# Second attention of a four-layer kernel: the preparation of batch 1 moved from the start into the first four steps

## Chip, cores and metric

The kernel runs on one core of a Trainium2 chip. The time is that of one execution on the device in microseconds; the number for a kernel is the median of several executions. The profile is of one execution of its own.

## What is computed

Four layers follow each other on x, of 4 batches with 512 rows of 256 numbers. Each layer adds the layer norm of what it makes of the layer norm of x:

```python
x = x + _layernorm(_L0_attn_ref(_layernorm(x), ...))   # 16 heads, rotary positions
x = x + _layernorm(_L0_ffn_ref(_layernorm(x), ...))    # 8 experts, 2 per row, capacity 640
x = x + _layernorm(_L1_attn_ref(_layernorm(x), ...))   # 16 heads, causal
x = x + _layernorm(_L1_ffn_ref(_layernorm(x), ...))    # 8 experts and a shared one
```

The change is in the third. Its reference, cut:

```python
qkv = x @ W_qkv.T
q, k, v = jnp.split(qkv, 3, axis=-1)                       # 16 heads of 16
attn = jnp.einsum('bhqd,bhkd->bhqk', q, k) * SCALE
attn = jnp.where(causal[None, None], attn, -jnp.inf)
out = jnp.einsum('bhqk,bhkd->bhqd', jax.nn.softmax(attn, axis=-1), v)
return out.transpose(0, 2, 1, 3).reshape(b, s, d) @ W_proj.T
```

## The kernel before, in words

**Stages.** Setup, first attention, experts, second attention and the dense last layer follow each other. Both attentions are written by the one function `attention_phase`; `rope` is true in the first, and the change touches only what runs where it is false. All order is written by hand: each engine has its own list of instructions, and semaphores tie them. VectorE, ScalarE (ACT), GpSimd (POOL), TensorE (PE) and SyncE (SP, which issues the loads and stores) all run the same two nested loops, over steps T and over eleven slots s, and each puts its part of a slot there.

**A step** is four heads of one batch: T = 4 b + g. TensorE writes scores with queries as rows, one unit per slot (`max_unit`, L966, three banks `ps_a`), and VectorE takes their row maxima (`unit_max`, L1277, L1283, L1288). After slot 10 VectorE splits the maxima into two parts (`split_max`, L1298, L1300), TensorE turns them (`less`, L996), ScalarE copies them under the stacked queries (L761). Then TensorE writes the scores again, turned and with the maximum taken off (`prob_unit`, L985, two banks `ps_b`, ten units, from slot 3 on, for the step before), ScalarE takes their exponentials (L906), GpSimd sets what lies behind the diagonal to zero (`causal`, L540), and one step later TensorE multiplies with the values (`pv`, L1006; all but the third part at slot 1 in `values_of_old`, which also holds `less`).

**Preparation of a batch.** The rows of the experts' result are fetched by indirect transfers (`gather`, L627, on GpSimd), weighted and summed (`combine_sum`, L1492, with statistics, L1495), normed over variance and root (`combine_variance`, L1500 to L1505; `combine_root`, L635, GpSimd), added to x (`combine_join`, L1513), measured again (`combine_stats`, L1520, variance and root as before), and the new x is normalised (`normalise`, L532, GpSimd). Then TensorE turns the rows (`yt`, L1062), ScalarE copies them (L732), and TensorE makes four projections of two halves each (`pr`, L1070). Each projection is read twice, by ScalarE for a high half (L748) and by VectorE for the rest, the low half (`lower_evac`, L1257). SyncE stores both to memory (`store_pieces`, L457, L461) and loads them again as stacked queries and keys of a step (`load_stacks`, L478). The values (`v`, L1080) are made of the same turned rows.

**What sets the order of these fills.** `misc_plan` writes down for each fill of TensorE at which (T, s) it starts and at which its result is read. They go through two banks in turn (`ps_m`, by the order of their starts), so a fill waits until the one before it in its bank has been read. For batch 1 the turned rows start in T = 0 at slots 8 and 9, the first projection at (0,10), the last at (1,10), the values at (3,6) and (3,10). The joins, statistics and variance of batch 1 run on VectorE ahead of the first step, its second root and its normalisation on GpSimd too. Batch 2's rows are fetched in T = 1, slots 0 to 3; their sums stand on VectorE at (1,5), (1,7), (1,9) and (2,0). GpSimd also subtracts parts of the last layer's weights (L707) at (2,4) and (2,6).

## Time and profile before

| | |
|---|---|
| median of 3 executions | 999.96 us |
| lowest, highest | 998.97, 1000.02 us |
| profiled execution | 1000.5 us |
| its span in the profile | 998.8 us |
| mean granted TensorE clock | 0.964 |
| TensorE, VectorE, ScalarE, GpSimd busy | 92%, 61%, 49%, 44% |
| share of the DMA queue that is issued by SyncE | 26.5% |

Times in the rows are microseconds from the span's start. The second attention's first maximum stands at 569.33 and its last steps end before 790. A matmul counts as busy from its start to its modelled end, so a full TensorE is one without idle time and not one at its peak. The granted clock is 1.0 at 2.4 GHz and 0.5 at 1.2 GHz. Text in square brackets at a row's end is idle time of that engine just before, and what ended it.

### The profile page before, as it was taken

The numbers are of one execution on the slowest core, as the hardware profiler recorded it, in microseconds if no ns is written. First come the engines' busy times: TensorE is split into PE (matmuls) and PEld (weight loads), VectorE is DVE, ScalarE is ACT, GpSimd is POOL, SyncE is SP. The second block draws the span as 40 slices with busy tenths as digits, with TensorE's granted clock in tenths as the row PEclk, the third lists the DMA queues.
The fourth block names the chain that finished last, engine by engine and source line by source line (L and its number), as shares of the span: only waits on it lengthen the run. The fifth ranks groups of instructions, "written<-read, shape, count | busy, mean of one in ns | idle before, by whom it ended". The sixth has DMA issues, their size and how long they took to land. (4 is left out here: it accounts for less than half of the span.)

```text
span 998.8 us, 16962 instructions
## 1 busy us (share of the span) xinstructions
PE 916.2 (92%) x5612; PEld 720.4 (72%) x5612; DVE 604.5 (61%) x1961; ACT 492.3 (49%) x887; POOL 439.0 (44%) x416
## 2 busy tenths in 40 slices
PE   7899999998779999999992889899999779999997
PEld 5566766765668999999992556566666468888886
DVE  6677797978643444444444778687687345363535
ACT  7266666755323443433345165667667444333332
POOL 5353444426634322322335546346353554535333
PEclk9799999999989999999996998999999999999999
DMA  5443222201225233233114673443521010202211
GB/s 197 146 175 121 87 75 96 75 28 43 85 87 175 97 111 136 96 135 136 42 42 138 206 227 93 150 153 101 175 69 33 1 54 1 96 29 89 76 43 42
DMA packets 51964, 98.88 MB, mean 99 GB/s; under 512 B 7579, under 2 KB 23835, under 8 KB 51766
## 3 DMA queue, kind: packets, MB, share of 16 engines
q1 hardware_dynamic: 48822, 89.62, 26.5%
q0 software_dynamic: 3072, 8.39, 2.6%
q8 instruction: 36, 0.59, 0.3%
q14 instruction: 34, 0.28, 0.1%
HBM read 61.63 MB, written 36.36 MB: 98 GB/s over the span
## 5 line engine op out<-in xcount | busy, mean ns | idle before, releaser
L906 ACT ACTIVATE a_probs<-a_ps_b 128x512 f32<-128x512 f32 x240 | 141.9, 602 | 69.5 <-PE a_ps_b L985 65.7
L540 POOL TENSOR_SCALAR_AFFINE_SELECT a_probs<-a_probs 128x512 f32<-128x512 f32 x128 | 80.9, 649 | 142.0 <-ACT a_probs L906 141.9
L2077 PE MATMUL exp_ps_o<-w_both,exp_h_hi 128*128 128x512 f32 x320 | 115.7, 402 | 0.0
L985 PE MATMUL a_ps_b<-a_q_st,a_k_st 104*128 104x256 f32 (+3 forms) x384 | 106.4, 340 | 5.8 <-ACT a_probs L906 3.5
L1277 DVE CUSTOM_DVE_ANT_0 a_masked_s<-a_ps_a,a_mask_f 128x512 f32<-128x512 f32 (+1 forms) x128 | 76.6, 621 | 36.1 <-PE a_ps_a L966 32.7
L1990 ACT ACTIVATE exp_h_hi<-shared 128x320 fp32r<-128x320 f32 x128 | 54.2, 439 | 88.1 <-PE shared L2060 86.7
L1277 DVE CUSTOM_DVE_ANT_0 a_masked_s<-shared,a_mask_f 128x512 f32<-128x512 f32 (+1 forms) x128 | 76.6, 620 | 32.1 <-PE shared L966 29.8
L2034 DVE SCALAR_TENSOR_TENSOR exp_h_lo<-shared,exp_h_hi 128x320 fp32r<-128x320 f32 x128 | 61.3, 490 | 56.7 <-ACT exp_h_hi L1990 52.1
L966 PE MATMUL a_ps_a<-a_k_st,a_q_st 96*128 96x512 f32 (+1 forms) x192 | 91.8, 496 | 4.2 <-DVE a_nmax L1277 4.0
L2223 POOL TENSOR_TENSOR dense_h_lo<-dense_mixed,dense_h_hi 128x512 fp32r<-128x512 f32 x40 | 53.1, 1329 | 96.3 <-ACT dense_h_hi L2288 96.3
L985 PEld LDWEIGHTS a_ps_b<-a_q_st,a_k_st 104*128 104x128 f32 x384 | 72.8, 196 | 28.8 <-ACT a_probs L906 16.2
L966 PE MATMUL shared<-a_k_st,a_q_st 96*128 96x512 f32 (+1 forms) x176 | 90.2, 521 | 3.1 <-DMA a_k_st<-scratch 3.1
L1006 PE MATMUL a_ps_pv<-a_probs,a_v 128*32 128x512 f32 (+3 forms) x1024 | 88.4, 454 | 2.7 <-POOL a_probs L540 2.7
L2079 PE MATMUL exp_ps_o<-w_both,exp_h_lo 128*128 128x256 f32 x320 | 89.7, 280 | 0.0
L2060 PE MATMUL shared<-exp_x_t_hi,w_hi 128*128 128x320 f32 x256 | 79.4, 310 | 2.6 <-DVE exp_h_lo L2034 1.4
L2060 PE MATMUL shared<-exp_x_t_lo,w_hi 128*128 128x320 f32 x256 | 79.1, 309 | 0.0
L2060 PE MATMUL shared<-exp_x_t_hi,w_lo 128*128 128x320 f32 x256 | 79.1, 309 | 0.0
L1963 POOL TENSOR_TENSOR w_both<-w_raw,w_both 128x2048 fp32r<-128x2048 f32 x8 | 37.1, 4638 | 86.7 <-ACT w_both L1980 86.7
L906 ACT ACTIVATE a_probs<-shared 128x512 f32<-128x512 f32 x80 | 48.3, 604 | 43.9 <-PE shared L985 39.6
L2077 PEld LDWEIGHTS exp_ps_o<-w_both,exp_h_hi 128*128 128x128 f32 x320 | 60.1, 188 | 12.9
L2518 DVE TENSOR_TENSOR dense_product<-dense_gated,dense_ps_u 128x512 f32<-128x512 f32 x40 | 27.5, 687 | 68.3 <-PE dense_ps_u L2308 61.0
L2288 ACT CAST dense_h_hi<-dense_mixed 128x512 fp32r<-128x512 f32 x40 | 24.8, 620 | 81.0 <-DVE dense_mixed L2537 53.2
(326 smaller groups left out, 2240.9 us busy)
## 6 DMA issues: line engine op xcount, KB each, us to landing
w_raw<-in_m_w SPq DMA_DIRECT2D x16, 1024.0 KB, 5.7
scratch<-a_hi SPq DMA_DIRECT2D x24, 512.0 KB, 3.0
dense_mix_rows<-mix_rows SPq DMA_DIRECT2D x9, 768.0 KB, 6.3
scratch<-a_lo SPq DMA_DIRECT2D x24, 256.0 KB, 3.0
a_q_st<-scratch SPq DMA_DIRECT2D x64, 96.0 KB, 2.3
a_k_st<-scratch SPq DMA_DIRECT2D x64, 96.0 KB, 2.4
exp_rows<-dispatched SPq DMA_DIRECT2D x9, 640.0 KB, 4.0
dispatched<-kept_sub SPq DMA_DIRECT2D x9, 512.0 KB, 2.8
```

Of the source, the lines that this page charges most:

```text
L540: nc.gpsimd.affine_select(out=blocks, in_=blocks, compare_op=ALU.is_ge, fill=0.0, base=0, pattern=[[0, HPG], [1, P]], channel_multiplier=- ...
L906: nc.scalar.activation(probs[:, k, :], ps_b[k % B_BANKS][:, :], ACT.Exp, scale=scale).then_inc(exps, 1)
L966: last = nc.tensor.matmul(ps[:, at:at + together * wd], q_st[t % STACKS][0:LEAD, h // PER_TILE, i * P:wd], k_st[t % STACKS][0:LEAD, h:h + ...
L985: last = nc.tensor.matmul(ps[:, at:at + wd], k_st[t % STACKS][0:TAIL, h, j * P:(j + 1) * P], q_st[t % STACKS][0:TAIL, h // PER_TILE, j * P ...
L1006: last = nc.tensor.matmul(ps_pv[h * VW:(h + 1) * VW, at:SEQ], v[:, b % 2, j, g * HPG + h, :], rhs, start=(j == 0), stop=(j == 2), skip_gro ...
L1277: nc.vector.tensor_tensor_reduce(masked_s[n % 2][:, 0:wd], ps[:, 0:wd], mask_f[:, SEQ - wd:SEQ], -1.0, -NEG, ALU.add, ALU.min, nmax[:, t % ...
L1990: nc.scalar.activation(h[0][:, f, half * HALF:(half + 1) * HALF], ps_u[n % U_BANKS][:, 0:HALF], ACT.Relu).then_inc(u_hi, 1)
L2034: nc.vector.scalar_tensor_tensor(h[1][:, f, cols], ps_u[n % U_BANKS][:, 0:HALF], 0.0, h[0][:, f, cols].bitcast(F32), ALU.max, ALU.subtract ...
L2060: last = nc.tensor.matmul(ps_u[(2 * f + half) % U_BANKS][:, 0:HALF], (w1["hi"], w1["lo"])[i][:, c, f * P:(f + 1) * P], x_t[j][:, c * CAP + ...
L2077: nc.tensor.matmul(bank[:, :], h[0][:, f, rows_at], w2["both"][:, f, :, :].rearrange("p k d -> p (k d)"), start=(f == 0), stop=False, skip ...
L2079: last = nc.tensor.matmul(bank[:, 0:D], h[1][:, f, rows_at], w2["hi"][:, f, :], start=False, stop=(f == FC - 1), skip_group_check=True)
L2223: nc.gpsimd.tensor_tensor(h[1][:, (m - 1) % H_BUFS, :], mixed[(m - 1) % 2][:, :], h[0][:, (m - 1) % H_BUFS, :].bitcast(F32), ALU.subtract) ...
```

## The change

For the second attention alone, everything of batch 1 that stood between its sums and its values is put later. On VectorE the four joins move from ahead of the first step to slots 0 and 1 of T = 1, the statistics to slots 2 and 3, the variance to slot 4. GpSimd's second root of batch 1 goes to (1,4), its four normalisations to (1,5), (1,6), (1,8) and (1,9), and batch 2's gathers from T = 1 to T = 0, so that they stand right behind the first root. The turned rows start at (2,2) and (2,4), the projections at (2,7), (2,9), (3,3) and (3,6), the values at (3,9) and (4,0). SyncE stores two of the four pieces in T = 2 and two in T = 3, with the load of the first stacks of batch 1 between them. Nothing is added to or taken from the work.

```diff
+        pr = project_order(rope)
+        if b == 1 and not rope:
+            put(("yt", b, 0), 2, 2, 2, 4)
+            put(("yt", b, 1), 2, 4, 2, 6)
+            put(("pr", b, pr[0]), 2, 7, 2, 9)
+            put(("pr", b, pr[1]), 2, 9, 3, 0)
...
+            put(("v", b, 0), 3, 9, 4, 0)
...
-                if g in (1, 2) and b + 1 < BATCH:
+                if not rope and T in (2, 3):
+                    for at in (2 * T - 4, 2 * T - 3):
+                        store_pieces(1, at)
+                elif g in (1, 2) and b + 1 < BATCH and (rope or b > 0):
...
-                combine_root(1, 1)
-                for i in range(TPB):
-                    normalise(1, i)
...
-                    if not rope and T in (1, 4) and s < TPB:
+                    if not rope and T in (0, 4) and s < TPB:
                         gather((T // 4 + 2) * TPB + s)
+                    if not rope and (T, s) == (1, 4):
+                        combine_root(1, 1)
+                    if not rope and T == 1 and s in (5, 6, 8, 9):
+                        normalise(1, (5, 6, 8, 9).index(s))
...
-                for i in range(TPB):
-                    combine_join(1, i)
-                for i in range(TPB):
-                    combine_stats(1, i)
-                combine_variance(1, 1)
...
+                    if not rope and T == 1 and s < 4:
+                        for i in (s % 2 * 2, s % 2 * 2 + 1):
+                            if s < 2:
+                                combine_join(1, i)
+                            else:
+                                combine_stats(1, i)
+                    if not rope and (T, s) == (1, 4):
+                        combine_variance(1, 1)
```

VectorE ahead of the first step, in the kernel before: from the variance of batch 1's sums to the first row maximum (the rows without a profile's name, ISA, are the maxima).

```order
L1500 BN_AGGR a1_c_moments<-a1_c_stats 128x2 x4
L1505 TENSOR_SCALAR a1_c_var<-a1_c_moments 128x4
L1513 SCALAR_TENSOR_TENSOR kept_x<-kept_sub,a1_c_inv,kept_x 128x256 x4
L1516 TENSOR_TENSOR kept_shift<-a1_c_moments,a1_c_inv 128x4
L1520 BN_STATS a1_c_stats<-kept_x 128x6 x4
L1500 BN_AGGR a1_c_moments<-a1_c_stats 128x2 x4
L1504 COPY kept_mean<-a1_c_moments 128x4
L1505 TENSOR_SCALAR a1_c_var<-a1_c_moments 128x4
L1257 TENSOR_TENSOR a1_lo0<-a1_ps_m0,a1_hi0 128x512
L1257 TENSOR_TENSOR a1_lo1<-a1_ps_m1,a1_hi1 128x512
L1277 ISA a1_masked_s0,a1_nmax<-a1_ps_a0,a1_mask_f 128x512
```

The same place in the changed kernel.

```order
L1514 BN_AGGR a1_c_moments<-a1_c_stats 128x2 x4
L1519 TENSOR_SCALAR a1_c_var<-a1_c_moments 128x4
L1271 TENSOR_TENSOR a1_lo0<-a1_ps_m0,a1_hi0 128x512
L1271 TENSOR_TENSOR a1_lo1<-a1_ps_m1,a1_hi1 128x512
L1291 ISA a1_masked_s0,a1_nmax<-a1_ps_a0,a1_mask_f 128x512
```

The four joins, the shift, the four statistics and the second variance have left the place between the first variance and the low halves.

TensorE at slots 9 and 10 of T = 2 and slot 0 of T = 3, in the kernel before: scores for the maxima (`ps_a`), scores for the probabilities (`ps_b`).

```order
L966 MATMUL a1_ps_a1<-a1_k_st2,a1_q_st2 128x512
L985 MATMUL a1_ps_b0<-a1_q_st1,a1_k_st1 128x384
L985 MATMUL a1_ps_b0<-a1_q_st1,a1_k_st1 128x128
L966 MATMUL a1_ps_a2<-a1_k_st2,a1_q_st2 128x256 x2
L970 MATMUL a1_ps_a2<-kept_mask_q,kept_identb 128x512
L985 MATMUL a1_ps_b1<-a1_q_st1,a1_k_st1 128x384
L985 MATMUL a1_ps_b1<-a1_q_st1,a1_k_st1 128x128
L966 MATMUL a1_ps_a0<-a1_k_st0,a1_q_st0 128x512
```

The same slots in the changed kernel, from the second half of the first projection (bank `ps_m0`) on.

```order
L1084 MATMUL a1_ps_m0<-a1_y_t,a1_w_qk 128x512
L1029 MATMUL a1_ps_m1<-kept_ident,a1_pv_sb 128x128 x4
L980 MATMUL a1_ps_a1<-a1_k_st2,a1_q_st2 128x512
L999 MATMUL a1_ps_b0<-a1_q_st1,a1_k_st1 128x384
L999 MATMUL a1_ps_b0<-a1_q_st1,a1_k_st1 128x128
L1084 MATMUL a1_ps_m0<-a1_y_t,a1_w_qk 128x512
L980 MATMUL a1_ps_a2<-a1_k_st2,a1_q_st2 128x256 x2
L984 MATMUL a1_ps_a2<-kept_mask_q,kept_identb 128x512
L999 MATMUL a1_ps_b1<-a1_q_st1,a1_k_st1 128x384
L999 MATMUL a1_ps_b1<-a1_q_st1,a1_k_st1 128x128
L1084 MATMUL a1_ps_m0<-a1_y_t,a1_w_qk 128x512
L980 MATMUL a1_ps_a0<-a1_k_st0,a1_q_st0 128x512
```

The second projection now starts between the scores of slots 9 and 10, in the same bank as the first.

GpSimd behind the first root of batch 1, in the kernel before: the second root, the normalisations, batch 2's gathers, and the first step's diagonals.

```order
L635 TENSOR_TENSOR kept_rstd<-a1_c_var,kept_minus_half 128x4
L532 TENSOR_SCALAR kept_sub<-kept_x,kept_mean,kept_rstd 128x256 x4
L627 DMA a1_rows2_0<-results,get_at 128x256 x2
L627 DMA a1_rows2_1<-results,get_at 128x256 x2
L627 DMA a1_rows2_2<-results,get_at 128x256 x2
L627 DMA a1_rows2_3<-results,get_at 128x256 x2
L540 AFFINE_SELECT a1_probs<-a1_probs 128x4x128 x4
```

The same in the changed kernel.

```order
L640 DMA a1_rows2_0<-results,get_at 128x256 x2
L640 DMA a1_rows2_1<-results,get_at 128x256 x2
L640 DMA a1_rows2_2<-results,get_at 128x256 x2
L640 DMA a1_rows2_3<-results,get_at 128x256 x2
L648 TENSOR_TENSOR kept_rstd<-a1_c_var,kept_minus_half 128x4
L545 TENSOR_SCALAR kept_sub<-kept_x,kept_mean,kept_rstd 128x256 x2
L553 AFFINE_SELECT a1_probs<-a1_probs 128x4x128
L545 TENSOR_SCALAR kept_sub<-kept_x,kept_mean,kept_rstd 128x256 x2
L553 AFFINE_SELECT a1_probs<-a1_probs 128x4x128 x3
```

The gathers have gone ahead of the second root, and the four normalisations stand in two pairs around the first diagonal.

## Rows read from the trace of the kernel before

**Rows 1.** The page: busy time by engine; loads with KB and us to landing.

```profile
PE 916.2 (92%) x5612; PEld 720.4 (72%) x5612; DVE 604.5 (61%) x1961; ACT 492.3 (49%) x887; POOL 439.0 (44%) x416
...
a_k_st<-scratch SPq DMA_DIRECT2D x64, 96.0 KB, 2.4
```

**Rows 2.** By stretch: length, busy us of PE, PEld, DVE, ACT, POOL; clock; DMA.

```profile
569.30:578.30 9.00, 7.58 (x21) 4.65 (x21) 6.98 (x27) 1.17 (x2) 7.91 (x8) 0.67 0.87 275
579.40:594.70 15.30, 13.90 (x57) 7.83 (x56) 11.97 (x37) 11.68 (x22) 6.34 (x8) 1.00 0.64 217
594.70:609.30 14.60, 13.29 (x70) 8.58 (x69) 14.28 (x54) 7.41 (x13) 6.44 (x8) 0.77 0.32 111
...
606.10:619.00 12.90, 12.45 (x82) 8.62 (x82) 10.06 (x44) 8.31 (x15) 8.32 (x9) 0.98 0.37 113
619.00:635.30 16.30, 13.41 (x86) 8.59 (x84) 8.64 (x31) 9.82 (x21) 10.69 (x12) 0.96 0.43 114
```

**Rows 3.** In order of time, VectorE before the first step: start, us, what, idle before.

```profile
563.89 1.67 DVE L1513 SCALAR_TENSOR_TENSOR kept_x<-kept_sub,a_c_inv,kept_x 128x256 f32<-128x256 f32 x4 [1.16 <-POOL a_c_inv L635]
...
567.55 1.52 DVE L1257 TENSOR_TENSOR a_lo<-a_ps_m,a_hi 128x512 fp32r<-128x512 f32 x2
569.33 0.69 DVE L1277 CUSTOM_DVE_ANT_0 a_masked_s<-a_ps_a,a_mask_f 128x512 f32<-128x512 f32 x1 [0.26 <-DVE a_lo L1257]
```

**Rows 4.** In order of time, TensorE at the first step's first scores.

```profile
566.21 0.95 PE L966 MATMUL a_ps_a<-a_k_st,a_q_st 96*128 96x512 f32 x3
```

**Rows 5.** In order of time, ScalarE at the last high half before the first step.

```profile
564.96 0.59 ACT L748 CAST a_hi<-a_ps_m 128x512 fp32r<-128x512 f32 x1 [1.13 <-PE a_ps_m L1070]
```

**Rows 6.** In order of time, SyncE: the issues of the loads for T1.

```profile
569.73 2.58 SPq L478 DMA_DIRECT2D a_q_st<-scratch  x4
572.35 1.82 SPq L478 DMA_DIRECT2D a_k_st<-scratch  x4
```

**Rows 7.** In order of time, GpSimd: the normalisation of batch 1.

```profile
568.84 4.85 POOL L532 TENSOR_SCALAR kept_sub<-kept_x,kept_mean,kept_rstd 128x256 f32<-128x256 f32 x4
```

**Rows 8.** In order of time, VectorE in T2: first maximum, a join, behind slot 9.

```profile
594.66 0.68 DVE L1277 CUSTOM_DVE_ANT_0 a_masked_s<-a_ps_a,a_mask_f 128x512 f32<-128x512 f32 x1
...
599.79 1.28 DVE L1513 SCALAR_TENSOR_TENSOR kept_x<-kept_sub,a_c_inv,kept_x 128x256 f32<-128x256 f32 x1
...
606.87 0.24 DVE L1308 RECIPROCAL a_rsum<-a_ps_m 128x16 f32<-128x16 f32 x1
```

**Rows 9.** In order of time, TensorE: turned maxima of three steps, (5,10) to (6,1).

```profile
609.51 0.55 PE L996 MATMUL a_ps_m<-a_identr,a_nm 128*104 128x128 f32 x4 [0.35 <-DVE a_nm L1300]
...
622.42 0.50 PE L996 MATMUL a_ps_m<-a_identr,a_nm 128*104 128x128 f32 x4
...
649.13 0.45 PE L966 MATMUL a_ps_a<-a_k_st,a_q_st 96*128 96x256 f32 x2
...
650.26 1.12 PE L1070 MATMUL a_ps_m<-a_y_t,a_w_qk 128*128 128x512 f32 x2 [0.22 <-DVE a_lo L1257]
...
654.45 0.50 PE L996 MATMUL a_ps_m<-a_identr,a_nm 128*104 128x128 f32 x4
```

**Rows 10.** In order of time, TensorE: probability matmuls without and with a projection between.

```profile
611.34 0.40 PE L985 MATMUL a_ps_b<-a_q_st,a_k_st 104*128 104x512 f32 x1
...
611.75 0.40 PE L985 MATMUL a_ps_b<-a_q_st,a_k_st 104*128 104x512 f32 x1
...
641.60 0.40 PE L985 MATMUL a_ps_b<-a_q_st,a_k_st 104*128 104x512 f32 x1
...
642.87 0.40 PE L985 MATMUL a_ps_b<-a_q_st,a_k_st 104*128 104x512 f32 x1
```

**Rows 11.** By stretch, as rows 2: lower clock levels and what came before.

```profile
596.30:599.70 3.40, 2.35 (x22) 1.05 (x14) 3.33 (x14) 1.58 (x4) 1.48 (x2) 1.00 0.85 287
599.70:606.50 6.80, 6.80 (x29) 5.60 (x22) 6.80 (x21) 3.50 (x7) 3.57 (x3) 0.50 0.08 30
...
633.80:637.20 3.40, 3.40 (x9) 2.25 (x9) 3.33 (x13) 1.92 (x6) 1.41 (x2) 0.51 0.00 0
```

More of the change, by code:

```diff
@@ L247, in misc_plan @@
         T = (b - 1) * GROUPS
+        pr = project_order(rope)
[4 more added lines that the diff above has]
+            put(("pr", b, pr[1]), 2, 9, 3, 0)
+            early(("pr", b, pr[2]), 3)
+            middle(("pr", b, pr[3]), 3)
+            put(("v", b, 0), 3, 9, 4, 0)
+            put(("v", b, 1), 4, 0, 4, 2)
+            continue
         if b == 1:
@@ L253, in misc_plan @@
             middle(("yt", b, 1), T)
-        pr = project_order(rope)
         late(("pr", b, pr[0]), T)
```

## Prediction, made before the changed kernel ran

> **What bounds the kernel now.** I read the page first, then tables by stretch of the second attention, then that stretch in order of time on each engine. The page has TensorE busy for most of the span [rows 1]: whatever adds matmul work to a step that TensorE fills makes that step longer. The table by step [rows 2] shows which steps those are. A step is called T, its eleven slots s, a place (T,s). In T0 (569.30 to 578.30) VectorE works 6.98 of 9.0 us and the granted clock is 0.67. In T1 (579.40 to 594.70) VectorE works 11.97 of 15.3. In T2 (594.70 to 609.30) VectorE works 14.28 of 14.6: VectorE sets the end of T2, and TensorE's low clock there (0.77) costs little. In T3 (606.1 to 619.0, cut at TensorE's own start of the step) TensorE works 12.45 of 12.9: TensorE sets the end. T4 has 2.9 us in which TensorE has nothing to do (16.30 less 13.41). So the change takes work away where VectorE or the start-up is late (T0, T1) and puts it where TensorE is full (T2, T3).
>
> **The start.** Before the first step VectorE runs the joins, statistics and variance of batch 1: from 563.89 to 567.55, 3.66 us, after a wait of 1.16 us for GpSimd's root [rows 3]. Only then come the two low halves of the last projections (567.55, 1.52 us), and the first row maximum starts at 569.33, though TensorE has had its first three score matmuls since 566.21 [rows 3, 4]. With the joins gone the low halves can follow the high halves; ScalarE ends the second at 564.96 + 0.59 = 565.55 [rows 5], so the second low half ends near 566.3, and the first maximum starts at 566.21 + 0.5 = 566.7. That is 2.6 us earlier. T0 then takes VectorE's own 7.0 us of work and ends at about 573.8, if TensorE keeps ahead; it has two transposes and half a projection less to do there.
>
> T1 also needs its stacked keys. SyncE issues their loads behind the stores of the low halves: those ended at 567.55 + 1.52 = 569.07, the loads went from 569.73 to 572.35 + 1.82 = 574.17 [rows 3, 6]. With the low halves ending at 566.3 the loads go from 567.0 to 571.4 and land 2.4 us later [rows 1], at 573.8. T1's first maximum then starts at about 574.3, against 579.4 before: 5.1 us earlier.
>
> **T1.** VectorE's work there was 11.97 us [rows 2]. Three low halves of 0.69 go (2.07) and the joins, statistics and variance come (3.66, [rows 3]): 13.6 us. TensorE loses six halves of projections in T1, so VectorE no longer waits for it, and 13.6 us is the length: T2 starts at 587.9 against 594.66.
>
> One cost is added that the sum of the parts doesn't hold. GpSimd now normalises batch 1 inside T1, four instructions of 1.21 us (4.85 in a row, [rows 7]), and VectorE has three weighted sums of batch 2 at the same slots, each with two inputs in SBUF. No row shows this pair side by side. The nearest is the join at 599.79, also with two SBUF inputs, which ran beside GpSimd's subtraction of the wide weights and took 1.28 us [rows 8], against about 0.42 each for the four in a row at 563.89 [rows 3]. So the bounds are nothing and 3 x 0.8 = 2.4 us; a gain has no reason, since the sums wait for nothing else. I take two of the three, 1.6: the first sum stands at slot 5, when GpSimd has only just got the variance of slot 4. T2 starts at 589.5, 5.2 us earlier than before. The Trainium skill, page "SBUF — State Buffer", section "SBUF: two separate sides", says that a VectorE operation with two SBUF inputs and a GpSimd operation that reads SBUF take one pair of ports in turn, whole instruction by whole instruction. The slow join agrees with that; by the rule all three would meet, and the result would be 0.8 us later than mine.
>
> **T2.** VectorE still sets the pace up to slot 9: from its first maximum (594.66) to the end of the maximum of slot 9 (606.87) it took 12.2 us [rows 8]. One low half leaves this stretch at its start, and the first new one (of the first projection of batch 1) stands right behind that maximum, so the low half ends at 589.5 + 12.2 = 601.7. Here is the new wait: the second projection is written into the same bank, and TensorE has to wait at (2,9) for that low half, with the maxima of slot 10 queued behind it on its engine. VectorE has the output's normalisation and one statistic left, and then runs dry. From there TensorE is the one that is late. It has the two halves of the second projection, slot 10, two slots of T3 and the values to do before the small matmuls of the maxima (L996). The same sequence with two halves of a projection stands between 649.13 and 654.45, 5.3 us, less a wait of 0.22: 5.1 [rows 9]. L996 comes at 606.8, against 609.51 before. Of the 5.2 us, 2.7 are left.
>
> **T3 and the first slots of T4.** From L996 to the next L996 it took 12.91 us (609.51 to 622.42, [rows 9]), with TensorE full. The last two projections add four halves. One half costs the distance between two probability matmuls with one between them (641.60 to 642.87, 1.27) less without (611.34 to 611.75, 0.41) [rows 10]: 0.86 us, four are 3.44. The values' groups only shift by three slots; one of the four slips behind the second L996, so both ends together see no change from them. There is a second wait for a bank: the values at (3,9) are written where the last projection was, and that has to be read by ScalarE and VectorE first. At (5,10) in the kernel before the same dependence, one slot farther away, still ended in a wait of 0.22 us at 650.26, 1.13 after the matmul of that slot [rows 9]; one slot nearer it is 0.22 + 0.91 = 1.1. So by slot 2 of T4: 2.7 - 3.44 - 1.1 = 1.85 us later than before.
>
> **Clock and slack.** TensorE stands still at (2,9) for about 3 us: it may be three maxima ahead of VectorE, at T2's 12.2 us for ten slots [rows 8] that is 3.7, with the low half 4.4, less its own 0.86 and 0.41 there [rows 10]. In the kernel before, a stretch in which it worked 2.35 of 3.4 us was followed by 6.8 us at the lower level, 1.2 GHz (clock 0.50) [rows 11]; there VectorE set the pace and it cost little. Now the lower level would fall on T3, where 3.4 us at half the clock lose 1.7. The bounds are 0 and 3.4 (all 6.8 us); I take 1.7. The Trainium skill, page "TensorE: Matmul & The Clock Gate", section "What's actually happening", says that the throttled state is the default and that activity releases it. The trace agrees, and it speaks against taking matmuls out of T0 and T1, which TensorE doesn't fill. On the other side, T4's 2.9 us without work may take up lateness; bounds 0 and 2.9, I take half, 1.45, as no row tells whether what TensorE waits for there moves with it.
>
> **Sum.** 1.85 + 1.7 - 1.45 = 2.1 us slower. The profiled execution took 1000.5 us (span 998.8 and some 1.7 around it) and the median is 999.96, 0.5 below; a difference carries over, so 1002.1.
>
> **Rivals.** *The early time is kept.* The ports cost nothing, TensorE's clock stays up through T2 and T3, and the 3.4 us at half the clock from 633.80 on, behind T4's idling [rows 11], go too, worth another 1.7: 2.1 - 1.6 - 1.7 - 1.7 = 2.9 us faster, 997.1. For it: TensorE gets denser from T2 on. Against it: the 3 us wait at (2,9) stands in the program. It decides at the granted clock between 600 and 620: all at the full level, and this rival holds. *The gathers crowd the loads.* GpSimd issues batch 2's eight gathers right behind the root at 563.9 instead of behind the four normalisations of 568.84 [rows 7], into the time in which T0's keys, the last stores and T1's loads move. In 569.30 to 578.30 the DMA engines were already at 0.87 [rows 2]. If T1's loads land at 576.3 instead of 573.8, all comes 2.5 later: 1004.6. For it: that share. Against it: 2.4 us is the median of 64 such loads [rows 1], many of them beside other transfers. It decides at T1's first score matmul, before or after 575. *It all goes into T4's slack.* The lateness of 1.85 to 3.55 is met by the 2.9 us; the result is 1000.0 to 1000.6. That the change doesn't do what it says I exclude: the built order has every named instruction at its new place.
>
> **Chances.** What a measurement of this kernel can tell from no change is about 0.2%, 2.0 us. My forecast's case (0 to 4.5 us slower) gets 0.55, of which 0.33 lie over 2.0; the kept time 0.27, of which 0.16 lie beyond 2.0; the crowded loads 0.13, all slower; the slack 0.05, all within. So faster 0.16, within 0.38, slower 0.46. The range reaches from the kept time (997.0) to the forecast with all three sums held up, all of the low clock and no slack: 2.1 + 0.8 + 1.7 + 1.45 = 6.05, cut a little, as all of these seldom meet: 1005.5.
>
> **What will show it.** First maximum at 566.7; T1's first score matmul near 574 with no wait of VectorE for GpSimd's root in between; VectorE's T1 at 13.6 to 16 us, with sums of 0.48 or of over 1 us beside GpSimd's normalisation; T2 starting at 589.5; a wait of TensorE at (2,9) of about 3 us ended by the low half; L996 at 606.8, then 16 to 18 us to the next; a wait of about 1.1 us at (3,9). I'm wrong if TensorE waits at neither bank, if T3 is as long as before, or if T1's end isn't set by VectorE.

## The result, and the profile after

| | before | changed |
|---|---|---|
| median of 13 executions each | 1000.02 us | 1006.41 us |
| lowest, highest | 997.91, 1004.50 us | 1003.14, 1009.79 us |
| ratio to the kernel before (95% interval) | | 1.0057 (1.0041 to 1.0073) |
| profiled execution, its span | 1000.5, 998.8 us | 1002.35, 1000.6 us |

The changed kernel is 5.7 us slower (4.1 to 7.3). The forecast was 2.1 us slower and a range up to 1005.5; the ratio puts the time at 1005.7 on the forecast's base of 999.96. The direction was right, the size not.

The two spans differ by 1.8 us only: this one execution took 1.7 us less ahead of the change, and 1.3 less behind the last mark below. So all that follows is counted from one instruction that both kernels have at the same place, ahead of everything that moved: GpSimd's first root of batch 1's sums, at 562.81 in the trace of before and at 561.13 in that of the changed kernel. A mark is the start of an instruction less the start of that root. "T1" and "T2" are VectorE's first maximum of the step, "T3", "T4", "T5" and "(14,1)" are TensorE's turned maxima (L996 before, L1010 now) at slot 1 of the step. Each kernel has two profiles; the second ones come from the runs before_once_more and after_once_more below.

| mark | before | changed | difference, first and second pair | forecast |
|---|---|---|---|---|
| first maximum | 6.52, 6.51 | 4.03, 4.09 | -2.5, -2.4 | -2.6 |
| T1 | 16.63, 16.65 | 15.78, 16.47 | -0.9, -0.2 | -5.1 |
| T2 | 31.85, 31.87 | 28.91, 29.60 | -2.9, -2.3 | -5.2 |
| T3 | 46.70, 47.58 | 47.12, 48.13 | +0.4, +0.6 | -2.7 |
| T4 | 59.61, 60.44 | 63.40, 64.40 | +3.8, +4.0 | (+1.85, two slots on) |
| T5 | 77.03, 77.88 | 81.82, 80.11 | +4.8, +2.2 | +2.1 |
| (14,1) | 190.76, 191.61 | 195.55, 193.86 | +4.8, +2.3 | +2.1 |

VectorE in the changed kernel, in order of time (start, us, what, idle before): where [rows 3] had the joins, the first maximum now stands; then T1's first, the four sums of batch 2, T2's first, and the low half behind slot 9.

```profile
565.16 0.69 DVE L1291 CUSTOM_DVE_ANT_0 a_masked_s<-a_ps_a,a_mask_f 128x512 f32<-128x512 f32 x1 [0.57 <-issue]
...
576.91 0.69 DVE L1291 CUSTOM_DVE_ANT_0 a_masked_s<-a_ps_a,a_mask_f 128x512 f32<-128x512 f32 x1 [1.23 <-PE a_ps_a L980]
...
583.83 0.48 DVE L1506 SCALAR_TENSOR_TENSOR kept_sub<-a_rows,gates 128x256 f32<-128x256 f32 x1
...
585.63 0.48 DVE L1506 SCALAR_TENSOR_TENSOR kept_sub<-a_rows,gates 128x256 f32<-128x256 f32 x1
...
587.86 0.77 DVE L1506 SCALAR_TENSOR_TENSOR kept_sub<-a_rows,gates 128x256 f32<-128x256 f32 x1
...
590.04 0.69 DVE L1291 CUSTOM_DVE_ANT_0 a_masked_s<-a_ps_a,a_mask_f 128x512 f32<-128x512 f32 x1
...
590.66 1.02 DVE L1506 SCALAR_TENSOR_TENSOR kept_sub<-a_rows,gates 128x256 f32<-128x256 f32 x1
...
602.56 0.69 DVE L1271 TENSOR_TENSOR a_lo<-a_ps_m,a_hi 128x512 fp32r<-128x512 f32 x1 [0.51 <-ACT a_hi L762]
```

SyncE there: the last issues of T1's loads, which answer to [rows 6].

```profile
566.18 2.89 SPq L488 DMA_DIRECT2D a_q_st<-scratch  x4
569.12 1.82 SPq L488 DMA_DIRECT2D a_k_st<-scratch  x4
```

TensorE there: T1's first scores, the wait at (2,9), the turned maxima of T3, the wait at (3,9), the turned maxima of T4 and T5. They answer to [rows 4, 9].

```profile
576.11 1.62 PE L980 MATMUL a_ps_a<-a_k_st,a_q_st 96*128 96x512 f32 x3 [3.21 <-DMA a_k_st<-scratch]
...
603.30 1.12 PE L1084 MATMUL a_ps_m<-a_y_t,a_w_qk 128*128 128x512 f32 x2 [1.89 <-DVE a_lo L1271]
...
608.25 0.50 PE L1010 MATMUL a_ps_m<-a_identr,a_nm 128*104 128x128 f32 x4
...
618.69 1.13 PE L1094 MATMUL a_ps_m<-a_w_v,a_y_t 128*128 128x256 f32 x4 [0.97 <-DVE a_lo L1271]
...
624.53 0.50 PE L1010 MATMUL a_ps_m<-a_identr,a_nm 128*104 128x128 f32 x4
...
642.95 0.50 PE L1010 MATMUL a_ps_m<-a_identr,a_nm 128*104 128x128 f32 x4
```

GpSimd there: the first root (the zero of all marks), the first and the last of batch 2's eight gathers, the second root, the normalisation in two pairs. They answer to [rows 7].

```profile
561.13 1.04 POOL L648 TENSOR_TENSOR a_c_inv<-a_c_var,kept_minus_half 128x4 f32<-128x4 f32 x1 [6.25 <-DVE a_c_var L1519]
562.37 1.05 POOL L640 DMA_INDIRECT a_rows<-results,get_at  x1 [0.19 <-issue]
...
571.56 1.00 POOL L640 DMA_INDIRECT a_rows<-results,get_at  x1 [0.30 <-issue]
583.53 1.04 POOL L648 TENSOR_TENSOR kept_rstd<-a_c_var,kept_minus_half 128x4 f32<-128x4 f32 x1 [10.98 <-DVE a_c_var L1519]
584.68 2.53 POOL L545 TENSOR_SCALAR kept_sub<-kept_x,kept_mean,kept_rstd 128x256 f32<-128x256 f32 x2
...
587.81 2.42 POOL L545 TENSOR_SCALAR kept_sub<-kept_x,kept_mean,kept_rstd 128x256 f32<-128x256 f32 x2
```

By stretch, with the columns of [rows 2]: T0, T1, T2, T3 and T4 of the changed kernel (the last two from one set of turned maxima to the next).

```profile
565.10:575.70 10.60, 5.82 (x24) 3.27 (x23) 7.22 (x27) 0.00 (x0) 5.93 (x6) 0.77 1.02 309
576.90:590.00 13.10, 12.70 (x38) 8.62 (x41) 12.88 (x48) 9.23 (x18) 6.35 (x6) 0.50 0.11 27
590.00:607.20 17.20, 14.47 (x89) 8.54 (x85) 15.65 (x53) 8.47 (x17) 8.58 (x11) 0.96 0.27 92
608.20:624.50 16.30, 15.33 (x90) 10.01 (x89) 10.87 (x34) 8.84 (x16) 8.89 (x10) 1.00 0.71 237
624.50:642.90 18.40, 14.96 (x86) 9.81 (x85) 10.14 (x33) 10.79 (x21) 9.82 (x12) 0.91 0.36 101
```

What is to be seen. The first maximum comes when it should. Then the gain is lost before T1 starts, in two ways. T0 takes 10.5 us (565.16 to 575.68) with 7.2 of work for VectorE in it, and T1's keys are late: SyncE has issued the last of T1's loads at 569.12 + 1.82 = 570.94, and TensorE gets its keys at 576.11, 5.2 us later; the DMA engines are full all through T0 (1.02) while the gathers run from 562.37 to 572.56. T1 itself is short: 13.1 us, VectorE busy for 12.88 of them, at a granted clock of 0.50 throughout (1.2 GHz), so that the low clock costs TensorE's time and not the step's. Both bank waits are there, 1.89 and 0.97 us. T3 runs at the full level and takes 16.3 us instead of 12.9. T4 is not shorter for the lateness.

### The profile page after: what moved, and what is told of

Same layout as the page of the kernel before. It is cut to its first block and busy times, and to the rows that moved or that the text cites. A ratio compares the mean times of both kernels' runs of the same rounds, so it can differ in the third digit from the quotient of the medians.

```text
span 1000.6 us, 16962 instructions
## 1 busy us (share of the span) xinstructions
PE 912.4 (91%) x5612; PEld 718.6 (72%) x5612; DVE 605.6 (61%) x1961; ACT 491.6 (49%) x887; POOL 438.7 (44%) x416
## 5 line engine op out<-in xcount | busy, mean ns | idle before, releaser
L1020 PE MATMUL a_ps_pv<-a_probs,a_v 128*32 128x512 f32 (+3 forms) x1024 | 86.2, 443 | 2.7 <-POOL a_probs L553 2.6
L2305 ACT CAST dense_h_hi<-dense_mixed 128x512 fp32r<-128x512 f32 x40 | 24.8, 620 | 81.0 <-DVE dense_mixed L2554 51.0
```

The costliest lines, as they stand in the source:

```text
L1020: last = nc.tensor.matmul(ps_pv[h * VW:(h + 1) * VW, at:SEQ], v[:, b % 2, j, g * HPG + h, :], rhs, start=(j == 0), stop=(j == 2), skip_gro ...
```

## The experiments

Each ratio is the time against executions of the kernel before between its own. Marks are counted as above. The first row is the changed kernel's first profile.

| run | T1 | T2 | T3 | T4 | T5 | (14,1) | ratio (95% interval) |
|---|---|---|---|---|---|---|---|
| changed kernel | 15.78 | 28.91 | 47.12 | 63.40 | 81.82 | 195.55 | 1.0057 (1.0041 to 1.0073) |
| gathers_held | 12.18 | 25.05 | 49.81 | 66.08 | 81.70 | 195.42 | 1.0052 (1.0034 to 1.0070) |
| no_gathers_2 | 12.54 | 25.67 | 43.81 | 60.09 | 78.57 | 192.33 | 1.0017 (0.9993 to 1.0041) |
| fills_late_alone | 14.64 | 26.54 | 46.45 | 62.71 | 78.64 | 192.39 | 1.0030 (1.0010 to 1.0049) |
| banks_apart | 16.48 | 29.62 | 45.45 | 61.20 | 76.82 | 190.54 | 1.0012 (0.9996 to 1.0028) |
| clock_kept | 17.04 | 30.18 | 49.44 | 65.72 | 81.32 | 195.05 | 1.0058 (1.0034 to 1.0082) |
| banks_apart_half_held | 13.79 | 26.92 | 42.75 | 58.50 | 76.56 | 190.29 | 0.9985 (0.9967 to 1.0003) |
| no_gathers_3 | 16.50 | 31.80 | 46.65 | 59.58 | 71.74 | 185.49 | 0.9955 (0.9936 to 0.9975) |
| before_no_gathers_3_again | 15.83 | 31.71 | 46.57 | 59.49 | 71.66 | 185.39 | 0.9971 (0.9952 to 0.9990) |
| after_no_gathers_3 | 16.68 | 29.81 | 48.24 | 64.51 | 77.95 | 191.69 | 1.0034 (1.0017 to 1.0051) |
| before_gathers_3_early | 15.65 | 31.30 | 46.19 | 59.10 | 71.26 | 184.99 | 0.9993 (0.9966 to 1.0020) |
| before_gathers_3_early_again | 15.83 | 31.43 | 46.30 | 59.20 | 71.36 | 185.08 | 0.9980 (0.9958 to 1.0001) |
| banks_apart_gathers_3_early | 17.69 | 35.03 | 50.32 | 66.06 | 79.51 | 193.24 | 1.0058 (1.0033 to 1.0084) |
| half_held_gathers_3_early | 14.92 | 27.77 | 45.89 | 61.69 | 75.13 | 188.88 | 1.0006 (0.9989 to 1.0024) |

**Theory and rivals.** Theory: the early time is lost to the gathers at the start of T1, and the projections cost their time in T2 and T3, with two waits for a bank on top. Rivals: the preparation inside T1 is what costs; the low clock in T1 does; the loss arises in T4 or behind it.

### Are T1's keys late because of the gathers?

First the gathers were only held back until T1's keys had landed.

```diff
+                    if not rope and (T, s) == (0, 0):
+                        pool.wait_ge(stacked[1], 16 * HPG * 2)
                     if not rope and T in (0, 4) and s < TPB:
                         gather((T // 4 + 2) * TPB + s)
```

> The changed kernel, but GpSimd issues batch 2's gathers only once T1's stacked keys have landed. Theory (the gathers crowd the loads of T1): in the changed kernel T1's first score matmul came 5.2 us after the last issue of its loads; without the gathers it comes 2.4 to 2.9 us after it, T1 and T2 start about 2.5 us earlier, VectorE sets the pace of both, so it carries on: 1.0030 of the kernel before instead of 1.0057. Rival (the loads are slow because of the stores and the loads of T2, or the gain is lost again at the bank wait of slot 9 in T2): T1's first score comes as late as before, or it comes earlier and L1010 of T3 doesn't; 1.005 to 1.006.

T1 starts 3.6 us earlier than in the changed kernel and T2 3.9; T3's turned maxima come 2.7 us later and the time stays (1.0052), as the rival had it. TensorE there, T1's first scores and the first values of T2:

```profile
578.11 1.62 PE L982 MATMUL a_ps_a<-a_k_st,a_q_st 96*128 96x512 f32 x3 [2.05 <-DMA a_k_st<-scratch]
...
593.55 1.93 PE L1022 MATMUL a_ps_pv<-a_probs,a_v 128*32 128x512 f32 x8 [1.80 <-POOL a_probs L553]
```

GpSimd there, first root, first and last gather:

```profile
566.74 1.04 POOL L648 TENSOR_TENSOR a_c_inv<-a_c_var,kept_minus_half 128x4 f32<-128x4 f32 x1 [7.95 <-DVE a_c_var L1521]
578.81 1.05 POOL L640 DMA_INDIRECT a_rows<-results,get_at  x1 [11.03 <-DMA a_k_st<-scratch]
...
588.19 1.00 POOL L640 DMA_INDIRECT a_rows<-results,get_at  x1 [0.30 <-issue]
```

SyncE's last issue ended at 574.12 + 1.82 = 575.94, the scores start 2.2 us later instead of 5.2. But the gathers occupy GpSimd until 589.19, 22.45 us after the root, so batch 1's second root and its normalisation come no earlier than in the changed kernel, and the diagonals behind them neither: TensorE waits 1.80 us for them. T2 took 24.8 us (25.05 to 49.81) instead of 18.2; the granted clock was 0.50 from 591.79 to 600.00, at its start. The experiment shows the crowding and not what it is worth. For that the gathers were left out, and with them ScalarE's wait for these rows (not shown below).

```diff
-                    if not rope and T in (0, 4) and s < TPB:
+                    if not rope and T == 4 and s < TPB:
```

> The changed kernel without batch 2's eight gathers (left out: the rows of batch 2 are then those fetched for batch 0). Holding the gathers back brought T1 3.6 us forward and then lost it, since GpSimd still issued them until 22.4 us after its first root and came late to the diagonals. Theory (the gathers take the early time, by the loads of T1 and by GpSimd's own time): T1's first score 11.0 to 11.5 us after that root instead of 15.0, T2 starts near 25 instead of 28.9 with no wait for a diagonal, the bank waits of T2 and T3 remain; 1.0010 to 1.0025 of the kernel before. Rival (the early time would have been lost in T2 and T3 anyway): T2 starts early, L1010 of T3 as late as in the changed kernel; 1.004 to 1.006.

TensorE there, in order of time: T1's first scores, the wait at (2,9), T3's turned maxima, the wait at (3,9).

```profile
573.76 1.62 PE L983 MATMUL a_ps_a<-a_k_st,a_q_st 96*128 96x512 f32 x3 [2.42 <-DMA a_k_st<-scratch]
...
600.89 1.12 PE L1087 MATMUL a_ps_m<-a_y_t,a_w_qk 128*128 128x512 f32 x2 [1.89 <-DVE a_lo L1274]
605.84 0.50 PE L1013 MATMUL a_ps_m<-a_identr,a_nm 128*104 128x128 f32 x4
...
616.28 1.13 PE L1097 MATMUL a_ps_m<-a_w_v,a_y_t 128*128 128x256 f32 x4 [0.97 <-DVE a_lo L1274]
```

T1's scores now come 573.76 - 562.03 = 11.7 us after the root instead of 15.0, and the 3.2 to 3.3 us stand unchanged at every later mark up to (14,1); the two bank waits are the same to the hundredth. Against the changed kernel's second profile it is 3.9 to 4.3 us up to T4 and 1.5 behind it, as T4 took 18.5 us here and 15.7 there. So early time at T1 is carried through T2 and T3, and the gathers took it. The interval of the ratio (0.9993 to 1.0041) agrees with 3.3 us less than 5.7.

The gathers hold up T0 as well as the keys. Without them T0, from 566.05 to 572.97, is VectorE's own work:

```profile
566.00:573.00 7.00, 5.04 (x24) 2.94 (x22) 6.84 (x27) 0.00 (x0) 0.00 (x0) 0.91 0.82 287
```

With the gathers held back it takes 6.9 us too, against 10.5 in the changed kernel. There T0 ended at 575.68 and T1 began at 576.91, so loads that came in time would by themselves have brought at most 1.2 us (2.0 in the second profile). The Trainium skill, page "DMA: Bandwidth & Descriptors", section "Queues, rings and completion order", says that each DMA engine takes the queues that have work in turn, a packet from each. That GpSimd's gathers so slow SyncE's loads agrees with 5.2 us from the last issue to the keys in the changed kernel against 2.2 with the gathers held.

### What do the late fills cost by themselves?

The kernel before, with nothing of the change but the new places of the turned rows, projections and values, and SyncE's stores to match.

```diff
+            put(("yt", b, 0), 2, 2, 2, 4)
+            put(("yt", b, 1), 2, 4, 2, 6)
+            put(("pr", b, pr[0]), 2, 7, 2, 9)
...
+                if not rope and T in (2, 3):
+                    for at in (2 * T - 4, 2 * T - 3):
+                        store_pieces(1, at)
```

> The kernel before, with only the later turned rows, projections and values and SyncE's later stores; joins, statistics, root and normalisation of batch 1 stand ahead of the first step and the gathers in T1, as before. Theory (what costs is projection work moved from the idle T0 and T1 into the full T2 and T3): T0 as before, VectorE in T1 2.1 us shorter, T2 starts 2 to 4 us earlier, slot 9 of T2 still waits for its bank, T3 is 16.3 us between the two L1010 instead of 12.9; 1.002 to 1.004 of the kernel before. Rival (what costs is the preparation inside T1, beside GpSimd and with the gathers ahead of the loads): without it the time is that of the kernel before, 0.999 to 1.001.

T2 starts 5.3 us earlier than before (26.54 against 31.85), more than expected, and at T3 nothing of it is left (46.45 against 46.70): T2 took 19.9 us, and behind the bank wait the granted clock was 0.71 to 0.72 from 600.12 to 606.12. T3 takes 16.3 us (62.71 - 46.45) as in the changed kernel. The time, 1.0030, is as the theory had it. The rival that blames the preparation in T1 alone falls: without it the kernel is slower too.

Next, the changed kernel with its fills moved by a slot or two, so that each bank has been read before it is wanted again.

```diff
-            put(("yt", b, 0), 2, 2, 2, 4)
-            put(("yt", b, 1), 2, 4, 2, 6)
-            put(("pr", b, pr[0]), 2, 7, 2, 9)
-            put(("pr", b, pr[1]), 2, 9, 3, 0)
+            put(("yt", b, 0), 2, 2, 2, 3)
+            put(("yt", b, 1), 2, 3, 2, 4)
+            put(("pr", b, pr[0]), 2, 6, 2, 8)
+            put(("pr", b, pr[1]), 2, 10, 3, 0)
             early(("pr", b, pr[2]), 3)
-            middle(("pr", b, pr[3]), 3)
+            put(("pr", b, pr[3]), 3, 5, 3, 7)
```

> The changed kernel, with the first projection of batch 1 one slot earlier, at (2,6), and the second one slot later, at (2,10), the fourth at (3,5): each bank has been read before the next fill wants it. Theory (the waits at slot 9 of T2, 1.89 us, and of T3, 0.97 us, stand on the path): they fall below 0.5 us together and 1.5 to 2.5 us come back; 1.0032 to 1.0042 of the kernel before. Rival (TensorE was only early and waits elsewhere instead): another wait of the same size appears in T2 or T3 and the time stays at 1.005 to 1.006.

TensorE with the fills so spread: the second projection, now at (2,10), T3's turned maxima, the values at (3,9), T4's turned maxima.

```profile
604.34 1.12 PE L1084 MATMUL a_ps_m<-a_y_t,a_w_qk 128*128 128x512 f32 x2 [0.42 <-DVE a_lo L1271]
...
608.52 0.50 PE L1010 MATMUL a_ps_m<-a_identr,a_nm 128*104 128x128 f32 x4
...
618.43 1.13 PE L1094 MATMUL a_ps_m<-a_w_v,a_y_t 128*128 128x256 f32 x4 [0.43 <-DVE a_lo L1271]
...
624.27 0.50 PE L1010 MATMUL a_ps_m<-a_identr,a_nm 128*104 128x128 f32 x4
```

The two waits fall from 2.86 to 0.85 us together. From T2's first maximum to T3's turned maxima it is 15.8 us instead of 18.2, T3 is 15.75 instead of 16.3: 2.9 us come back, and 1.0012 says 4.5 of 5.7; the two agree within their error. The theory had 1.5 to 2.5 us and 1.0032 to 1.0042, so the gain is larger than forecast; T2 gave back 2.4 us where its wait shrank by 1.5, and what the rest came from was not separated. What remains in T3 against 12.9 is the four halves, less the one half of the values that slips into T4, and the wait of 0.43.

### Does the low clock in T1 cost?

The changed kernel, with matmuls that compute nothing ahead of TensorE's wait for T1's keys.

```diff
+                            if not rope and T == 1:
+                                turn_identity(nc, ps_b[1], ident, 24)
                             pe.wait_ge(stacked[T % STACKS], ...
```

> The changed kernel, with 24 turns of the identity on TensorE ahead of its wait for T1's keys, so that it works through the 3.2 us in which it stood still there. Theory (VectorE sets T1's pace, 12.92 us of work in 13.13): T1 runs at the full clock and is as long as before; the time is within 0.05% of the changed kernel, 1.0052 to 1.0062 of the kernel before. Rival (the low clock, 0.50 all through T1, costs: TensorE turned the maxima 1.7 us behind T2's start): T2's turned maxima come 1.5 us earlier and the end with them, 1.004 of the kernel before.

By stretch, T1 and T2 with the turns:

```profile
579.70:592.90 13.20, 10.62 (x39) 7.07 (x41) 12.93 (x49) 9.39 (x18) 6.40 (x6) 0.75 0.06 16
592.90:610.20 17.30, 14.57 (x82) 8.82 (x75) 15.87 (x53) 7.79 (x15) 8.71 (x11) 0.90 0.28 91
```

Only half of T1 was lifted: its mean clock went from 0.50 to 0.75, as the level fell again in its second half. TensorE needs 10.62 us there instead of 12.70, and T1 is as long as before, since VectorE is busy for 12.93 of 13.20. That the time, 1.0058, is the same too proves less, as the low level came back behind the wait at (2,9), where TensorE is the late one:

```profile
605.60:609.40 3.80, 3.80 (x10) 2.27 (x10) 2.78 (x12) 0.60 (x1) 0.74 (x2) 0.64 0.54 207
```

T2 took 18.1 us there from turned maxima to turned maxima, at a mean clock of 0.91, and 16.5 at 1.00 in the changed kernel. A full clock through all of T1 was not reached.

### Where does T4 come in?

The difference at T4 is 3.8 to 4.0 us in both pairs of profiles, but at T5 it is 4.8 in one and 2.2 in the other. T4 took 17.4 us in both profiles of before and 18.4 and 15.7 in those of the changed kernel. In the profiles of both kernels TensorE and ScalarE stand still there, while GpSimd issues batch 3's gathers (620.53 to 631.36 in before). The second pair of profiles was taken for that:

> The kernel before, for a second profile of it: T4 took 17.4 us in the first one, with 3.4 us at the low clock in it, and 15.6 to 15.9 in the profiles of four changed ones out of five. If the low clock in T4 comes and goes between executions of one kernel, T4 is near 15.6 here; if it belongs to the kernel before, 17.4.

> The changed kernel, for a second profile of it. If the first was typical: T1's first score about 15 us behind GpSimd's first root, T2 18.2 us and T3 16.3 us from the first maximum or the turned maxima to the next turned maxima, and the last of these about 4.8 us later than before, counted from that root; T4 between 15.6 and 18.4, as the low clock falls into it or not.

Their single times were 999.44 and 998.43 us; their marks stand in the first table. T4 took 17.4 us in both profiles of before, and varies in the changed kernel. T4 of the changed kernel's second profile:

```profile
624.65:640.36 15.71, 13.43 (x87) 8.40 (x85) 9.97 (x32) 10.72 (x21) 9.64 (x12) 1.00 0.40 119
```

Its length goes with the granted clock in it. In the changed kernel and the versions of it with the gathers in T4 it is 15.6 to 15.7 us at 1.00 (after_once_more, gathers_held, banks_apart, clock_kept) and 18.1 to 18.5 at 0.81 to 0.91 (the first profile, no_gathers_2, banks_apart_half_held); before it is 17.4 at 0.90. Only fills_late_alone, 15.9 at 0.89, stands apart. Then batch 3's gathers were left out, and ScalarE's wait for their rows with them (not shown), first in the kernel before.

```diff
-                    if not rope and T in (1, 4) and s < TPB:
+                    if not rope and T == 1 and s < TPB:
```

> The kernel before without batch 3's eight gathers in T4 (left out: the rows of batch 3 are then those fetched for batch 1). In every trace TensorE and ScalarE stand still some 2 to 7 us behind the first gather of such a series, with a finished matmul whose reader starts up to 2.5 us late. Theory (while GpSimd issues gathers, signals of TensorE reach other engines late): T4, 17.4 us from one set of turned maxima to the next in the kernel before, falls to 14.5 to 15.5; 0.9970 to 0.9985 of the kernel before. Rival (these stalls have another cause, and the gathers only stand beside them): T4 stays at 15.6 to 17.4, 0.9992 to 1.0008.

T4 by stretch, columns as in [rows 2]; the kernel before:

```profile
622.40:639.80 17.40, 14.51 (x82) 8.76 (x81) 9.79 (x33) 10.12 (x20) 9.81 (x12) 0.90 0.40 107
```

without batch 3's gathers:

```profile
622.20:634.40 12.20, 12.18 (x83) 7.74 (x82) 9.62 (x32) 9.89 (x20) 2.53 (x5) 1.00 0.22 67
```

and the changed kernel without them:

```profile
624.20:637.70 13.50, 13.30 (x87) 8.44 (x86) 9.37 (x32) 10.50 (x21) 2.54 (x5) 1.00 0.20 61
```

The gathers cost the kernel before 5.2 us in T4 (17.4 less 12.2), and the time without them is 0.9955; both are more than the theory had (14.5 to 15.5 us, 0.9970 to 0.9985). An estimated 1.7 of the 5.2 is the low level that followed in T4, 3.4 us at 0.51 [rows 11], which is gone with the gathers. What the forecast called T4's 2.9 us of slack was their doing. Without them TensorE fills T4 in either kernel, and the changed one carries 1.1 us more matmul work in it (13.30 against 12.18), the half of the values that slipped there. With the step made steady the change was measured again:

> The changed kernel without batch 3's eight gathers in T4 (left out: the rows of batch 3 are then those fetched for batch 1). The changed kernel is 3.8 to 4.0 us late at the start of T4, and T4 itself took 18.4 and 15.7 us in two profiles of it. Theory (the loss is made up to T4, and T4 only adds a lottery): T4 takes 12.2 us, and the difference to the kernel before with the same gathers left out is 3 to 4.5 us; with that one at 0.9955, 0.9985 to 1.0000 of the kernel before. Rival (a part of the 5.7 us arises in T4 or behind it): the difference falls below 2 us, or T4 takes over 13 us.

> The kernel before without batch 3's gathers (left out as above), as the partner of after_no_gathers_3 on one chip: 0.9940 to 0.9970 of the kernel before, T4 12.2 us.

On one chip 1.0034 against 0.9971 is 0.63%, 6.3 us; the marks give 5.0 us at T4 (64.51 less 59.49), 6.3 at T5 (77.95 less 71.66) and 6.3 at (14,1). So the loss is made in T1 to T4 and nothing is added behind. T4 has a part in it: it took 13.4 us (77.95 less 64.51) against 12.2, over the 13 that the rival named. The theory had T4 at 12.2, a difference of 3 to 4.5 us and at most 1.0000, and missed all three; T1 stood 0.85 us later here, where it was 0.2 to 0.9 earlier in the other pairs.

### Versions built from this

On top of the fills of banks_apart, half of batch 2's gathers were held back.

```diff
+                    if not rope and (T, s) == (0, 2):
+                        pool.wait_ge(stacked[1], 16 * HPG * 2)
```

> The changed kernel with the fills of banks_apart, and the second half of batch 2's gathers held back until T1's keys have landed; the first half goes out in T0 as before. Theory (two separate losses, the bank waits and the gathers beside T1's loads; GpSimd is free again before batch 1's variance): T1 starts 1.5 to 3 us earlier than in banks_apart, which stood at 1.0012, and that is kept: 0.9980 to 1.0000. Rival (only the bank waits cost; the early time isn't kept): 1.0005 to 1.0020.

T1 starts at 13.79 instead of 16.48, and the 2.7 us stand unchanged at T3 and T4; the wait at the second projection is 1.1 us, and (14,1) stands 0.5 us before the first profile of the kernel before: 0.9985, an interval that just holds 1. Both losses are separate, and taking most of both away turns the change into at best a small gain.

Three placed batch 3's gathers elsewhere: in the kernel before one tile at a time at (1,5), (1,8), (2,1) and (2,7); in banks_apart right behind batch 2's; in banks_apart_half_held one tile behind batch 2's and three at (2,8) to (2,10).

```diff
-                    if not rope and T in (1, 4) and s < TPB:
-                        gather((T // 4 + 2) * TPB + s)
+                    if not rope and T == 1 and s < TPB:
+                        gather(2 * TPB + s)
+                    if not rope and (T, s) in ((1, 5), (1, 8), (2, 1), (2, 7)):
+                        gather(3 * TPB + ((1, 5), (1, 8), (2, 1), (2, 7)).index((T, s)))
```

> The kernel before, with batch 3's gathers taken out of T4 and put, one tile at a time, at (1,5), (1,8), (2,1) and (2,7), where VectorE sets the pace and TensorE is ahead of it. Without them T4 took 12.2 us instead of 17.4 and the kernel 0.9955. Theory (late signals cost only where an engine has nothing else to do): T4 falls to 12 to 13 us and T1 and T2 grow by 0 to 2; 0.9960 to 0.9980 of the kernel before. Rival (the gathers cost as much wherever they stand): T1 and T2 grow by 4 to 5 us; 0.9995 to 1.0010.

> The kernel before with batch 3's gathers at (1,5), (1,8), (2,1) and (2,7) instead of T4, beside its partner without them. Its turned maxima came 5.8 to 6.6 us earlier than in the two profiles of the kernel before, but its time was unclear, 0.9966 to 1.0020. Theory (the gathers cost next to nothing there): within 0.1% of the kernel without batch 3's gathers, 0.9950 to 0.9975. Rival (they take elsewhere what they give in T4): 0.9985 to 1.0005.

> The changed kernel with the fills of banks_apart, and batch 3's gathers right behind batch 2's, ahead of batch 1's variance, where GpSimd has no other work. banks_apart stood at 1.0012. Theory: T4 falls from 15.6 to 12.2 us, the start of T1 stays late (16.5 us after GpSimd's first root), and GpSimd comes to the root of batch 1 at 22 to 23 us as before: 0.9965 to 0.9985 of the kernel before. Rival (the longer series of gathers holds up T1 and GpSimd by as much as it frees in T4): 1.0000 to 1.0015.

> banks_apart_half_held (0.9985) with batch 3's first tile fetched right behind batch 2's last and the other three at slots 8 to 10 of T2, none in T4. Theory: T4 falls to 12 to 13 us; 0.9940 to 0.9965 of the kernel before. Rival (GpSimd comes late to the diagonals of T1's probabilities at the start of T3, and T3 waits for them): T3 grows by 2 us or more; 0.9970 to 0.9990.

In the first (the diff), T4 takes 12.2 us in both profiles and (14,1) comes as early as with the gathers left out; by marks they cost nothing at these places. The time, 0.9993 and then 0.9980 (beside 0.9971 with the gathers left out), is not clearly faster than the kernel before, though the marks are 5.7 to 6.6 us earlier; that stays unexplained. In the second, T4 fell to 13.45 us, but the gathers now ran into T1, and TensorE stood there for 5.45 us, by the profile for ScalarE's copy of the turned maxima:

```profile
585.93 0.80 PE L999 MATMUL a_ps_b<-a_q_st,a_k_st 104*128 104x512 f32 x1 [5.45 <-ACT a_q_st L775]
```

T2 started at 35.03 instead of 29.62: 1.0058, so the rival held. In the third T4 fell from 18.1 to 13.4, T1 started 1.1 later and T2 grew from 15.8 to 18.1: 1.0006, above what either the theory or the rival had. None beats the kernel before beyond its interval.

## Why the prediction was right or wrong

**The first maximum: right.** 2.5 us earlier, forecast 2.6.

**T0 and T1's keys: wrong, and the largest miss.** The failed step is "the loads go from 567.0 to 571.4 and land 2.4 us later", and with it "T0 then takes VectorE's own 7.0 us of work", whose condition, that TensorE keeps ahead, did not hold. The loads were issued 1.2 us later than forecast (until 570.94 + 1.68 = 572.62, counted on the trace of before) and landed 5.2 us behind that. T0 took 10.5 us, so that by itself it would have put T1 3.1 us behind the forecast's 11.5 after the root (575.68 is 14.55 after it). T1 came 0.2 to 0.9 us earlier, not 5.1. This was the second rival, the gathers that crowd the loads, held at 0.13 and priced at 2.5; no_gathers_2 and gathers_held show it, worth 3.2 to 3.6 us. The rival named the loads alone; that the gathers stretch T0 too neither it nor the forecast had. The 1.2 us of late issue are not the gathers': without them the last issue ends 9.7 us after the root, and 9.8 with them. The median of 64 loads was the wrong row: they seldom run beside gathers.

**T1's length: mis-sized the other way.** Forecast 15.2 (13.6 and 1.6 for shared ports), measured 13.1. Of the four sums the first two took 0.48, as three of the four did before, the second of them inside GpSimd's first pair of normalisations (584.68 to 587.21); the third took 0.77 beside the second pair, the fourth, already in T2, 1.02 beside the diagonals. That is 0.3 in T1 and 0.5 in T2, not 1.6 in T1. The other 0.8 lies in the 13.6 of work: VectorE was busy for 12.88 us, these 0.3 included. The Trainium skill, page "SBUF — State Buffer", section "SBUF: two separate sides", has the later of the two wait for the whole instruction. The trace agrees only in part: the fourth sum's 0.5 fits beside diagonals of 0.64, but the sum at 585.63 shows no wait at all, and the third, begun 0.05 us behind the start of a normalisation of 1.21, lost 0.3; so here the measurement decides. Clock low in T1: not foreseen, and nearly free, as VectorE sets the pace; it waits 0.23 us for TensorE early in T2.

**T2: the mechanism right, the wait smaller.** TensorE waits at (2,9) for the low half, 1.89 us, forecast 3. The low half ended 13.2 us after T2's start, forecast 12.2 (the slow fourth sum, 0.23 and 0.51 of waits), and from there to the turned maxima of T3 it took 5.0, forecast 5.1. That TensorE is the late one from there on is what banks_apart shows.

**T3: right.** The wait at (3,9) was 0.97, forecast 1.1, and T3 grew by 3.4 us: four halves at 3.44 and the wait, less the one half of the values (0.86) that slipped into T4, make 3.55.

**Clock and slack: wrong in both terms, which nearly cancelled, by luck.** T3 ran at the full level in both profiles, so the 1.7 us were not lost. The mechanism exists, as clock_kept and fills_late_alone show, where the level fell behind the wait at (2,9) and T2 took 18.1 us from turned maxima to turned maxima; in the changed kernel it took 16.5 at 1.00. Full level through T2's end and T3 was also the sign that the prediction set for *The early time is kept*; the sign came, the time was not kept, so it could not decide that rival. T4 took nothing up: with the gathers out of the way it grew by 1.3 us. In the second pair it was 1.7 us shorter than before, at a clock of 1.00 against 0.90, which goes with the clock and not with slack. The 2.9 us "in which TensorE has nothing to do" were a stall of other origin, and idle time whose cause a profile doesn't name is no slack.

**The sum.** Forecast 2.1, measured 5.7 (and 6.3 in the steady pair). By the first pair of profiles, which ends at +4.8: T1 came 4.25 us later than forecast; T1 itself was 2.07 shorter; T2 was 0.91 longer; T3 1.17 shorter, as the half of the values that the forecast counted there stood in T4; and T4 grew by 1.0 where slack and clock together were to leave 0.25. 2.1 + 4.25 - 2.07 + 0.91 - 1.17 + 0.75 is 4.77. None of the three signs that the prediction named for being wrong appeared: TensorE waited at both banks, T3 was longer, VectorE set T1's end. The miss lay ahead of them. The range ended at 1005.5 because its upper end left the crowded loads out.

What stays open: the marks of the two plain pairs end 2.3 to 4.8 us apart and the medians 6.4. The changed kernel's first profile is of a short execution, 1002.35 us, below the lowest of the 13; what the longer ones lose beyond it no profile shows. T4's length varies between executions of the changed kernel by 2.7 us, and which length is usual for either kernel was not measured.

## What to carry to other kernels

A step that leaves an engine's queue pulls forward what stood behind it: here the moved normalisation let eight gathers start 10 us earlier (1.2 us behind the first root instead of 11.1), into a burst of loads that the next step waits for and into a step that took 10.5 us for it instead of 6.9. Time a load by rows with the same neighbours, not by the median of all. And work belongs where its engine idles: four halves of a projection were hidden in T0 and T1, where VectorE or the loads set the pace, and cost their full 0.86 us each in T3, plus a wait wherever the one before in the same bank had not been read.

## What was not expected of the hardware

While GpSimd issues indirect gathers, other engines can stand still though nothing that the profile shows holds them. In T4 of the kernel before a probability matmul of TensorE:

```profile
624.19 0.40 PE L985 MATMUL a_ps_b<-a_q_st,a_k_st 104*128 104x512 f32 x1
```

ended at 624.59, and ScalarE, idle, began to read it 1.8 us later:

```profile
626.40 0.60 ACT L906 ACTIVATE a_probs<-a_ps_b 128x512 f32<-128x512 f32 x1 [2.38 <-PE a_ps_b L985]
```

In banks_apart the same stood in T0, with the gathers there: TensorE's scores in three, modelled to end at 569.51, and VectorE's next maximum:

```profile
568.47 1.04 PE L980 MATMUL a_ps_a<-a_k_st,a_q_st 96*128 96x512 f32 x3
```

```profile
571.46 0.69 DVE L1291 CUSTOM_DVE_ANT_0 a_masked_s<-a_ps_a,a_mask_f 128x512 f32<-128x512 f32 x1 [2.45 <-remote]
```

With the gathers held back that maximum started 0.67 us behind the one before it (571.99, 572.66). That the gathers cause it is shown (T4: 17.4 us with them, 12.2 without; T0: 10.5 and 6.9); that it is a late signal of TensorE and not something else is only argued. For it: in T4 VectorE's next maximum, whose scores ended at 624.35, started at 626.37, within 0.03 us of ScalarE, and in the program both wait there for nothing of GpSimd's. One tile at a time in T1 and T2, as in before_gathers_3_early, they cost nothing that the marks show; in a series of sixteen, as in banks_apart_gathers_3_early, they stopped TensorE for 5.45 us in T1 too (ScalarE's copy, which in the program waits for the turned maxima alone, began at 585.30, 5.6 us behind their end), which speaks against the theory that it costs only where an engine has nothing else to do.
